# Three GRU graph layers and an attention layer: the row of scores through memory, and new orders of the engines

### What does this kernel compute?

```python
def gnn(x, adj, weight, w_ih, w_hh, b_ih, b_hh):
    A = (adj != 0).astype(x.dtype)
    h = x
    for i in range(3):
        m = einsum('bnd,de->bne', h, weight[i])
        aggr = einsum('bst,bsd->btd', A, m)
        gi, gh = aggr @ w_ih.T + b_ih, h @ w_hh.T + b_hh      # split in r, z, n
        r, z = sigmoid(i_r + h_r), sigmoid(i_z + h_z)
        n = tanh(i_n + r * h_n)
        h = (1 - z) * n + z * h
    return h

def gat(x, adj, W, a):
    h = einsum('bnf,fo->bno', x, W)
    s1, s2 = h @ a[:128, 0], h @ a[128:, 0]
    e = leaky_relu(s1[:, :, None] + s2[:, None, :], 0.2)
    att = softmax(where(adj > 0, e, -9e15), axis=1)
    return elu(einsum('bij,bjo->bio', att, h))

x = layernorm(x + gnn(x, adj, ...))
out = layernorm(x + gat(x, adj, ...))
```

### What does the change do?

Graphs 0 to 14 no longer use `spread_s1`: SyncE writes the 512 scores of s1 from 128 partitions to a line in memory, and a second transfer reads that line back, broadcast to all 128 partitions, into one of two buffers `s1_row` in SBUF, from which `leaky` reads. Graph 15 keeps the transposes. The last units are in another order, and all five queues are ordered anew: weights for the folded products are fetched before the others, xT and the first adjacency tile before x, the attention products of graphs 8 to 13 stand elsewhere among the last units. Some waits are added, such as the one in `attend`.

```diff
+    ROWS = B - 1
...
     UNITS = [(0, 0), (1, 0), (0, 1), (1, 1), (0, 2), (2, 0)]
-    UNITS += [(t - k, k) for t in range(3, B - 1) for k in (2, 1, 0)]
-    UNITS += [(B - 3, 2), (B - 1, 0), (B - 2, 1), (B - 1, 1), (B - 2, 2), (B - 1, 2)]
+    UNITS += [(t - k, k) for t in range(3, 14) for k in (2, 1, 0)]
+    UNITS += [(12, 2), (13, 1), (13, 2), (14, 0), (15, 0), (14, 1), (15, 1), (14, 2), (15, 2)]
...
+        s1_row = [sb(f"s1_row{n}", [P, N]) for n in range(2)]
+        s1_line = nc.dram_tensor("s1_line", [2, N], f32, kind="Internal").ap()
...
+            def put_s1(b):
+                sp.wait_ge(s12_made, b + 1)
+                if b >= 2:
+                    sp.wait_ge(s1_row_in[b % 2], 16 * (b // 2))
+                with nc.allow_non_contiguous_dma(reason="a row of 512 scores from 128 partitions"):
+                    sp.dma_start(s1_line[b % 2].rearrange("(s p) -> p s", p=P), attention(b).s12[:, 0, :])\
+                        .then_inc(s1_put[b % 2], 16)
+
+            def get_s1(b):
+                sp.wait_ge(s1_put[b % 2], 16 * (b // 2 + 1))
+                if b >= 2:
+                    sp.wait_ge(leaky_done, NT * (b - 1))
+                sp.dma_start(s1_row[b % 2][:, :], s1_line[b % 2:b % 2 + 1, :].broadcast_to([P, N]))\
+                    .then_inc(s1_row_in[b % 2], 16)
...
+            load_xT(0)
+            load_first_adj(0)
             load_x(0)
-            load_first_adj(0)
             load_first_adj(1)
             load_first_adj(2)
-            load_xT(0)
             load_first_adj(3)
...
-            for t in range(6, 15):
+            for t in range(7, 11):
                 b = t - LAG
+                load_x(t)
                 load_adjT(b)
-                store(b - 3)
-                load_x(t)
+                load_x_res(b + 1)
+                store(b - 4)
                 load_xT(t + 1)
+                put_s1(b)
+                get_s1(b)
                 load_adj(t + 1)
-                load_x_res(b + 1)
...
                 pe.wait_ge(div_made, b + 1)
                 pe.wait_ge(exp_done, NT * b + NT)
+                if 1 <= b < ROWS:
+                    pe.wait_ge(elu_made, b)
...
-                spread_s1(b)
...
+            act.dma_start(w_all[:, W0:WHH], weights[:, W0:WHH]).then_inc(w_in, 16)
             act.dma_start(w_all[:, WHH:GWT], weights[:, WHH:GWT]).then_inc(whh_in, 16)
-            act.dma_start(w_all[:, W0:WHH], weights[:, W0:WHH]).then_inc(w_in, 16)
...
             def leaky(b, j):
                 g = attention(b)
-                act.wait_ge(s1_spread, b + 1)
-                nc.scalar.activation(g.prob[:, j, :], gat_bank(b)[:, :], ACT.Prelu, bias=g.s12[:, 1, j:j + 1], alpha=ALPHA)\
+                if b < ROWS:
+                    act.wait_ge(s1_row_in[b % 2], 16 * (b // 2 + 1))
+                    row = s1_row[b % 2]
+                else:
+                    act.wait_ge(s1_spread, b - ROWS + 1)
+                    row = gat_bank(b)
+                nc.scalar.activation(g.prob[:, j, :], row[:, :], ACT.Prelu, bias=g.s12[:, 1, j:j + 1], alpha=ALPHA)\
                     .then_inc(leaky_done, 1)
...
+            message_z(13, 1)
+            turn_h3(12)
+            attend(10)
+            turn_h(13, 1)
+            times_w(10)
...
+            turn_h(14, 0)
+            attend(11)
+            aggregate(14, 1)
...
+            turn_h(15, 1)
+            attend(12)
+            turn_h3(14)
+            aggregate(15, 2)
...
             attend(13)
             turn_h3(15)
             times_w(13)
-            spread_s1(14)
             spread_s1(15)
             attend(14)
```

More of the change, by code:

```diff
@@ L206, in gnn_gat_kernel @@
         s1_spread = sem("s1_spread")
+        s1_put = [sem(f"s1_put{n}") for n in range(2)]
+        s1_row_in = [sem(f"s1_row_in{n}") for n in range(2)]
         masked = sem("masked")
@@ L293, in _ @@
             load_xT(2)
+            load_adj(2)
             load_x(2)
+            load_x_res(0)
             load_adjT(0)
             load_xT(3)
-            load_x_res(0)
-            load_adj(2)
+            load_adj(3)
             load_x(3)
-            load_adjT(1)
[L301 to L305, removed]
+            load_xT(4)
+            load_x_res(1)
+            load_x_res(2)
+            load_adj(4)
@@ L306, in _ @@
+            put_s1(0)
+            get_s1(0)
+            load_x(4)
+            load_adjT(1)
+            put_s1(1)
             load_xT(5)
+            get_s1(1)
             load_adj(5)
-            load_x_res(2)
+            load_x(5)
             load_adjT(2)
-            load_x(5)
+            load_x_res(3)
             load_xT(6)
+            put_s1(2)
+            get_s1(2)
             load_adj(6)
-            load_x_res(3)
-            for t in range(6, 15):
+            load_x(6)
+            load_adjT(3)
@@ L322, in _ @@
-            load_adjT(12)
-            store(9)
[L324 to L328, removed]
+            load_x(11)
+            load_adjT(8)
+            load_x_res(9)
+            store(4)
+            load_xT(12)
+            put_s1(8)
+            load_adjT(9)
+            load_adj(12)
+            store(5)
+            load_x(12)
+            get_s1(8)
+            load_adj(13)
+            put_s1(9)
@@ new lines, in _ @@
+            load_xT(13)
+            load_adj(14)
+            get_s1(9)
+            load_x(13)
+            store(6)
+            load_x_res(10)
+            load_adj(15)
+            load_adjT(10)
+            put_s1(10)
+            load_x_res(11)
+            get_s1(10)
+            load_adjT(11)
+            load_x(14)
+            load_adjT(12)
+            load_x(15)
+            load_xT(14)
+            load_x_res(12)
+            load_x_res(13)
+            store(7)
+            load_xT(15)
@@ L329, in _ @@
+            put_s1(11)
+            get_s1(11)
+            load_x_res(14)
+            put_s1(12)
+            get_s1(12)
+            load_adjT(13)
+            put_s1(13)
+            get_s1(13)
+            load_adjT(14)
+            load_x_res(15)
+            store(8)
+            load_adjT(15)
+            store(9)
+            put_s1(14)
+            get_s1(14)
             store(10)
-            load_x_res(15)
-            load_adjT(15)
             store(11)
@@ L457, in _ @@
                 root(b + 1, 0)
+                low_xT(t + 1)
+                low_h(t, 0)
                 add_elu(b)
-                low_h(t, 0)
                 low_x(t + 1)
                 divide_x1(b + 1)
-            low_xT(14)
+            root(6, 1)
+            low_h(9, 1)
+            products(8)
+            root(8, 0)
+            low_xT(11)
+            low_h(10, 0)
+            low_xT(12)
+            low_x(11)
+            products(9)
+            root(9, 0)
+            low_h(10, 1)
+            add_elu(7)
+            low_x(12)
+            low_h(11, 0)
+            divide_x1(8)
+            root(7, 1)
+            products(10)
+            low_x(13)
+            low_h(11, 1)
+            root(10, 0)
+            low_h(12, 0)
+            add_elu(8)
+            low_xT(13)
+            divide_x1(9)
+            low_x(14)
+            low_h(12, 1)
+            low_h(13, 0)
+            root(8, 1)
+            divide_x1(10)
+            low_xT(14)
+            products(11)
+            low_x(15)
+            root(11, 0)
+            add_elu(9)
+            low_h(13, 1)
+            low_xT(15)
+            products(12)
+            root(12, 0)
             root(9, 1)
-            low_h(12, 1)
-            products(11)
-            root(11, 0)
+            divide_x1(11)
             add_elu(10)
-            low_h(13, 0)
-            low_x(14)
-            low_h(13, 1)
-            root(10, 1)
[L472 to L487, removed]
+            products(13)
+            low_h(14, 0)
+            root(13, 0)
+            low_h(15, 0)
+            low_h(14, 1)
+            divide_x1(12)
+            add_elu(11)
+            low_h(15, 1)
+            root(10, 1)
             products(14)
             root(14, 0)
+            root(11, 1)
+            divide_x1(13)
+            add_elu(12)
             root(15, 0)
@@ L753, in _ @@
             message_r(3, 0)
+            turn_h(2, 1)
             message_n(3, 0)
-            turn_h(2, 1)
             message_z(3, 0)
-            attend(0)
             turn_h3(1)
             aggregate(2, 2)
-            times_w(0)
-            hidden_r(2, 2)
+            attend(0)
             hidden_n(2, 2)
             turn_h(3, 0)
-            for t in range(4, 14):
-                b = t - LAG
-                message_r(t - 2, 2)
-                hidden_z(t - 2, 2)
-                message_n(t - 2, 2)
-                spread_s1(b)
[L770 to L775, removed]
+            hidden_r(2, 2)
+            times_w(0)
+            message_r(2, 2)
+            hidden_z(2, 2)
+            message_n(2, 2)
+            message_z(2, 2)
+            aggregate(3, 1)
+            hidden_n(3, 1)
+            hidden_r(3, 1)
```

(481 more changed lines are left out.)

593 lines of the change are left out of this document (253 added, 340 removed).

### Where does the old version spend its time?

How to read it: one execution, slowest core, us unless ns; L and a number is a source line. 1 busy time by engine, 2 the same in 40 slices (tenths; PEclk the granted TensorE clock), 3 DMA queues, 4 the chain that set the end, 5 groups by cost and what they waited for, 6 DMA issues and landing times.

```text
span 430.5 us, 6585 instructions
## 1 busy us (share of the span) xinstructions
PE 400.2 (93%) x1778; PEld 302.1 (70%) x1778; DVE 383.3 (89%) x855; ACT 358.2 (83%) x711; POOL 224.5 (52%) x250
## 2 busy tenths in 40 slices
PE   2999999999999999999999999999999999899372
PEld 1677777777878687787878687787878777675242
DVE  1668999999999999999999999999999989989854
ACT  2556689798989899898989899898989759888885
POOL 1315172619375572919375572919375462644454
PEclk9999999999999999999999999999999999999687
DMA  8453313516052341616052241616053204020002
GB/s 254 165 233 113 158 30 124 215 49 246 25 198 97 100 179 40 244 51 244 26 206 88 104 168 47 245 50 245 26 200 117 93 19 160 1 97 2 25 1 97
DMA packets 15011, 51.47 MB, mean 120 GB/s; under 512 B 1792, under 2 KB 2304, under 8 KB 11008
## 3 DMA queue, kind: packets, MB, share of 16 engines
q1 hardware_dynamic: 14400, 50.34, 33.5%
q10 hardware_dynamic: 576, 0.73, 0.5%
HBM read 46.86 MB, written 4.19 MB: 119 GB/s over the span
## 4 chain that ended last, share of the span: by engine, by line
PE 85%; DVE 6%; ACT 3%; issue 3%; DMA 1%; POOL 1%; DVEq 0%; ACTq 0%; POOLq 0%
PE p_agg L551 19%; PE p_gat L648 11%; PE p_r L503 5%; PE p_z L503 5%; PE p_z L505 5%; PE p_z L504 5%; PE p_r L504 5%; PE p_r L505 5%; PE p_nat L610 5%; PE p_gat L674 3%; PE p_in L503 2%; PE p_in L504 2%; PE p_in L505 2%; PE p_hn L503 2%; PE p_hn L505 2%
## 5 line engine op out<-in xcount | busy, mean ns | idle before, releaser
L551 PE MATMUL p_agg<-edge,nat_lo 128*128 128x512 f32 x188 | 75.5, 402 | 1.0 <-DVE edge L1332 1.0
L551 PE MATMUL p_agg<-edge,nat_hi 128*128 128x512 f32 x188 | 73.7, 392 | 0.0
L399 POOL TENSOR_TENSOR x_div<-x,inv_sum 128x512 f32<-128x512 f32 x15 | 15.6, 1041 | 108.3 <-DVE inv_sum L1432 108.3
L424 POOL TENSOR_TENSOR hT_lo<-hT,hT_hi 128x512 fp32r<-128x512 f32 x32 | 42.9, 1341 | 39.9 <-ACT hT_hi L939 39.9
L648 PE MATMUL p_gat<-prob,x_div 128*128 128x512 f32 x120 | 55.5, 606 | 1.5 <-POOL x_div L399 1.5
L1426 DVE CUSTOM_DVE_ANT_0 prob<-prob,off 128x512 f32<-128x512 f32 x64 | 52.6, 830 | 0.1
L978 ACT ACTIVATE prob<-prob,neg_max 128x512 f32<-128x512 f32 x64 | 46.0, 724 | 1.5 <-DVE neg_max L1426 1.5
L935 ACT ACTIVATE p_in<-p_in,cols 128x512 f32<-128x512 f32 x48 | 31.9, 665 | 13.7 <-DVE p_in L1350 13.5
L389 POOL TENSOR_TENSOR prod<-y,wa_mid 128x1024 f32<-128x1024 f32 x15 | 35.9, 2393 | 13.9 <-DVE y L1383 13.9
L551 PEld LDWEIGHTS p_agg<-edge,nat_lo 128*128 128x128 f32 x188 | 35.3, 188 | 9.8 <-issue 2.3
L648 PEld LDWEIGHTS p_gat<-prob,x_div 128*128 128x128 f32 x120 | 23.2, 195 | 25.6 <-issue 22.4
(11 more groups left out here) (136 smaller groups left out, 1130.7 us busy)
## 6 DMA issues: line engine op xcount, KB each, us to landing
adjT_in<-in_adjT SPq DMA_DIRECT2D x16, 1024.0 KB, 5.5
adj_in<-in_adj SPq DMA_DIRECT2D x15, 1024.0 KB, 4.8
x_nat<-in_x SPq DMA_DIRECT2D x16, 256.0 KB, 2.6
hT<-in_xT SPq DMA_DIRECT2D x16, 256.0 KB, 2.6
x_res<-in_x SPq DMA_DIRECT2D x16, 256.0 KB, 5.1
out<-out_nat SPq DMA_DIRECT2D x15, 256.0 KB, 4.1
adj_in<-in_adj SPq DMA_DIRECT2D x4, 256.0 KB, 6.9
w_all<-in_weights ACTq DMA_DIRECT2D x1, 384.0 KB, 6.4
```

Of the source, the lines that this page charges most:

```text
L424: nc.gpsimd.tensor_tensor(hT_lo[g % RING][:, :], hT[g % RING][(k + 1) % 2][:, :], hT_hi[g % RING][:, :].bitcast(f32), ALU.subtract).then_i ...
L551: last = nc.tensor.matmul(p_agg[:, :], part[g % RING][:, s * D:(s + 1) * D], edge[g % RING][:, s, :], start=(s == 0 and part is nat_lo), s ...
```

### What were the times without the change?

| | us |
|---|---|
| time, median of 3 runs | 432.93 |
| the profiled execution's own time | 432.42 |
| span of its trace | 430.5 |
| TensorE (PE) busy | 400.2 (93%) |
| VectorE (DVE) busy | 383.3 (89%) |
| ScalarE (ACT) busy | 358.2 (83%) |
| GpSimd (POOL) busy | 224.5 (52%) |
| chain that ended last, share of PE | 85% |

### Faster or slower?

Run time went up by 33.6%.

The changed kernel takes 578.82 us (median of 4 runs, 576.09 to 579.88) against 432.84 (now the median of 4 runs): 1.336 times the time before, interval 1.331 to 1.341. The profiled execution took 579.61 us, its span is 577.8 us.

What follows compares the result with a forecast made beforehand. TensorE was taken to bound the middle of the kernel. Savings of 7 us (transposes), 1.5 us (head) and 2 us (tail) made 10.5: 432.9 - 10.5 = 422.4, predicted as 422.5 us, between 416.5 and 429.5.

Steps and rivals of the forecast that it cites:

- the two transfers: Per graph, two dependent transfers, each at least 2.6 us from issue to landing: 5 to 6 us from scores to first row.
- the strongest slower case: Four-byte pieces make the row about 1.3 us late each round, stopping ScalarE's queue, then TensorE: 442 us; slower overall had 0.10.
- A chance of 0.10: The chance given to the changed kernel being slower, against 0.85 faster and 0.05 the same.
- The expected gain: Over the whole kernel, savings in the rounds, head and tail were to total 10.5 us, from 432.9 to 422.4 us.
- Transposes: In the loop, removing p_gat transposes from TensorE saves 0.62 us a graph; fourteen count, 8.7 us, of which 7 were counted.
- Head: At the start, where TensorE waits until 7.74 us for weights, fetching the first-needed weights first saves 1.5 us.
- Tail: From 330 to 400 us and in the closing chain, filler attention products and scores not awaiting their bank save 2 us.
- TensorE set the pace: Mid-kernel, TensorE is busy for all of every stretch from 75 to 330 us, so work leaving it saves time.
- VectorE had room: Mid-kernel, VectorE is 96% busy; its 23.3 us or so per round still fits under the expected 23.6 us round.

### Why was the prediction wrong?

**Main cause.** Each graph's scores are written to memory as 512 pieces of 4 bytes, where neighbouring partitions write neighbouring words of one 2 KB line. That write takes 9.2 us to be reported landed, whereas it takes 2.2 us with the same pieces 512 bytes apart and ordered by partition, and 1.4 us as 128 pieces of 16 bytes. With these the kernel took 437.0 and 436.5 us instead of 578.8, so this write costs 142 us of the 146. (Neither gives `leaky` the row that it needs: they price the write.)

**How 9 us become 10 us a round.** The row needs 14.3 us (the write and the read behind it), and in the new orders there are 5.7 us of other ScalarE work to hide it. In the round read, ScalarE then stops in order for 8.6 us, and the other engines behind it; a round goes from 24.2 to 33.9 us. With `leaky` reading a row that was always there, transfers still issued, the time was 482.1 us: 97 us are this wait. The remaining 50 us go with the transfers' effect on the other loads and stores: in the kernel with the unread row VectorE waited 33.1 us for the transposed adjacency, without transfers not at all. In the changed kernel SyncE stood 124.8 us waiting for the writes to land, 8.3 us a graph, with loads behind it. Without that wait the write still costs time: with only the writes issued, and nobody waiting for them, the kernel took 466.9 us and the adjacency landed in 10.2 us, while without any transfer it took 432.2 us with 4.8 us. How the 50 us divide further stays open.

The Trainium skill, "DMA: Bandwidth & Descriptors", section "Queues, rings and completion order", says that the semaphore increment of a transfer lands only after every earlier write of the same DMA engine. The late landing of loads behind the write (10.2 instead of 4.8 us) is in line with it, but the trace shows more than it states: the packets of these loads are late too, with 0.29 MB moved in the first 8 us instead of 2.47 MB.

**The step that failed.** I priced the two transfers at "at least 2.6 us" each, "so 5 to 6 us", from loads of 256 KB, and the strongest slower case at a row 1.3 us late. The mechanism of that case, late row, ScalarE stopped in order, TensorE with it, is what happened; its size was off by a factor of six to seven (8.6 us late). No row of the trace before held a write of scattered 4-byte pieces, so the nearest row was no lower and no upper bound. One row that the sum left out warned that few bytes need not land soon: a load of 4 KB (`cols`, at the start, on ScalarE's queue) took 6.8 us. A chance of 0.10 was too small for a price that I did not have. The second transfer was nearer: 5.7 us in the changed kernel, 4.2 us in the kernel with 128 pieces.

The Trainium skill, "DMA: Bandwidth & Descriptors", section "Anatomy of one DMA — SWDGE (gpsimd) path", gives, for transfers issued from GpSimd, about 2.0 us of fixed cost plus bytes by bandwidth, most of the fixed cost being the wait for the write's receipt. The writes here are issued from SyncE; their 1.4 and 2.2 us are of that size. The 9.2 us are not, though in the round read 7.2 of the 8.8 us lie behind the last piece.

**The expected gain was not there either.** With the transfers left out and a constant row in place, the new orders without transposes took 432.2 us, 1.3 us below the kernel before on the same chip (433.5), not 10.5. And two cheap transfers cost more than that: with the write in 128 pieces the kernel took 436.5 us, 4.3 us more than without transfers.
- Transposes, 7 us expected: I took 0.62 us a graph from the busy time of the group. But matmuls overlap, and busy time runs to the end of the last one. In the timeline of the kernel before, what counts is from start to start, 0.36 us:

```profile
206.07 0.60 PE L639 MATMUL p_gat<-ident,s 128*128 128x128 f32 x4
206.43 0.48 PE L503 MATMUL p_z<-agg_hi,wc_lo 128*128 128x512 f32 x1
```

  The round fell by 0.23 us. The product with W, eight matmuls, grew from 0.89 to about 1.13 us in the chain; that the rest went there is not shown.
- Head, 1.5 us expected from fetching the weights first: in that kernel graph 2's attention product started 0.3 us later. Its chain no longer begins with the weights, landed at 7.61 us, but with the first adjacency tile, landed at 9.20 us.
- Tail, 2 us expected: 0.6 us less from graph 7's product on, in one trace of each kernel, and less than the runs of that kernel differ (429.9 to 432.6 us).

TensorE set the pace, as I said, and VectorE had room. Right premises about the bottleneck did not matter, as the new dependency was longer than its slack.

### What carries over to other kernels?

When an on-chip transpose is replaced by a trip through memory, price the trip from issue to landing for that very access pattern, and set it against the slack between producer and consumer in in-order queues. Let the write go out in pieces as long as the source allows, or spread it, rather than let many partitions write neighbouring words: here that one pattern was worth 142 us. Either way the reader must then take the scores in the order in which they stand, which no run here did. And what leaving out a group of matmuls gives is read from start to start, not from its busy time.

### What was not expected of the hardware?

- 512 writes of 4 bytes side by side were moved within 1.5 us of their issue and landed 7.2 us after that; 512 bytes apart, and ordered by partition, they landed in 2.2 us. What takes the time isn't shown, nor at which distance it ends: only 512 bytes was tried.
- The Trainium skill, "DMA: Bandwidth & Descriptors", section "Specifications", says that transfers under 512 bytes miss the line rate, as the DMA engine then reads, modifies and writes. No run here tests that rate. What the runs add is that size alone does not set the time to landing: pieces of 4 bytes landed in 2.2 us apart and in 9.2 us side by side.
- Such a write delays loads issued behind it on the same queue, to 10.2 us for 1 MB that otherwise land in 4.8 us; their packets are held back too (0.29 MB instead of 2.47 MB in 8 us).
